# A graph attention layer with routed experts: adjacency products shared by two heads

## The diff under test

An adjacency matmul takes, where it can, the second branch of heads h and h+1 at once: on the lower half of the nodes in even heads, on the upper half in odd heads. The other half of that head then has only mask matmuls. Head h writes PSUM columns 0 to 131 of a node tile and head h+1 columns 99 to 230; VectorE clears the 33 columns that they share once head h is taken out. The tables of four heads are kept in one buffer, prepared two heads ahead; where heads h and h+1 lie at the two ends of it (h = 3, 7, 11) the two are multiplied one by one. adjT holds the byte 240 in place of 112, which as fp8 has the other sign, so the negated copy falls away. There are 12 masks (8 before), one buffer for VectorE's compares (5 before), the halves alternate after 4, 2, 2, 2, 2 and 4 masks, and ScalarE's and VectorE's loops over heads are written out. In head 0 TensorE takes the adjacency products of the upper half ahead of the first mask.

```diff
-    NT, NM = 11, 8
+    NT, NM, NB = 11, 12, 4
...
-        above = [after(f"above{k}", [P, N], U8) for k in range(len(DVE_TILES))]
+        above = after("above", [P, N], U8)
-        tables = [after(f"tables{k}", [P, T, 3 * VC], F16) for k in range(2)]
+        tables = after("tables", [P, NB, T, 2 * VC], F16)
...
+        def linked_heads(h, half):
+            if half == 1 and h in (0, H - 1):
+                return 1
+            return 2 if h % 2 == half else 0
+        def first_column(h, half):
+            return 0 if linked_heads(h, half) else 3 * DC
...
             def evacuate_low(h):
                 wait(act, head_done, h)
                 for half in range(2):
-                    act.wait_ge(head_summed, h * 2 + half + 1)
+                    if half == 0:
+                        act.wait_ge(low_summed, h + 1)
+                    else:
+                        act.wait_ge(mask_used, (h + 1) * T)
...
-                    adj_b[k] = (adj_b[k] + lonely) * EDGE
+                    adj_b[k] = (adj_b[k] + lonely) * LINK
...
             def split(h, k):
...
-                dve.tensor_scalar(tb[:, :, 2 * VC:3 * VC]..., tb[:, :, 0:2 * VC]...[:, :, :, DC:VC], -1.0, None, ALU.mult)
...
             def combine_half(h, half):
...
+                ins = dve.tensor_tensor(both[:, s, :], node_ps[:, s, first:first + VC], both[:, s, :], ALU.add)
+                if linked_heads(h, half) == 2:
+                    ins = dve.memset(node_ps[:, s, 3 * DC:4 * DC], 0.0)
+                ins.then_inc(sums_free, 1)
...
             def compare(d):
+                wait(dve, mask_ready, h * T + DVE_TILES[d - 1] + 1 if d else (h - 1) * T + DVE_TILES[-1] + 1)
...
+                    if h == 0 and j == 3:
+                        values(1)
+                        split(1)
+                    if j == 9 and h + 2 < H:
+                        values(h + 2)
+                    if j == 12 and h + 2 < H:
+                        split(h + 2)
...
+            def linked(h, half, j, n, first):
+                cols = slice(n * P, (n + 1) * P)
+                k, left = h % NB, linked_heads(h, half)
+                if left == 2 and k + 1 < NB:
+                    ins = pe.matmul(node_ps[:, n, DC:7 * DC].rearrange("p (k b c) -> p k b c", k=2, b=3)[:, :, 0:3:2, :],
+                                    adjT[:, j, cols].bitcast(F8),
+                                    tables[:, k:k + 2, j, :].rearrange("p k (b s c) -> p k b s c", b=2, s=2)[:, :, :, 1, :],
+                                    start=first, stop=False, skip_group_check=True)
+                else:
+                    for g in range(left):
+                        ins = pe.matmul(node_ps[:, n, (1 + 3 * g) * DC:(4 + 3 * g) * DC]..., adjT[:, j, cols].bitcast(F8),
+                                  tables[:, (h + g) % NB, j, :]..., start=first and g == 0, stop=False, ...)
+            GROUPS_OF_MASKS = ((0, 4), (4, 2), (6, 2), (8, 2), (10, 2), (12, 4))
...
+                for a, count in GROUPS_OF_MASKS:
+                    for half in range(2):
+                        left = linked_heads(h, half)
+                        for j in range(a, a + count):
+                            if half == 0:
+                                pe.wait_ge(mask_ready, h * T + j + 1)
+                            if j == 0:
+                                pe.wait_ge(sums_free, h * 2 + 1 + half)
+                            for n in halves[half]:
+                                if left and not early:
+                                    linked(h, half, j, n, opens)
+                                ins = above_only(h, half, j, n, opens)
+                            if half == 1:
+                                ins.then_inc(mask_used, 1)
```

More of the change, by code:

```diff
@@ L53 @@
 EDGE = 112.0
+LINK = 240.0
 OFF = 4096
@@ L122, in gnn_moe @@
     XB = 4
-    NT, NM = 11, 8
-    assert len(ACT_TILES) % NT == 0 and T % NM == 0
+    NT, NM, NB = 11, 12, 4
+    assert len(ACT_TILES) == NT
     s1T_dram = nc.dram_tensor("s1T_dram", (H, N), F32, kind="Internal").ap()
@@ L167, in gnn_moe @@
         steep_b = after("steep_b", [P, H, T], F32)
-        steep_now = after("steep_now", [P, 2, T], F32)
         bmax = after("bmax", [P, H], F32)
@@ L196, in gnn_moe @@
         MAIN = cursor[0]
+        value = at(CONST, "value", [P, T, VC], F32)
         adjT = at(MAIN, "adjT", [P, T, N], U8)
-        above = [after(f"above{k}", [P, N], U8) for k in range(len(DVE_TILES))]
         relus = [after(f"relu{k}", [P, N], F8) for k in range(NT)]
-        hid = after("hid", [P, T, H, DC], F32)
-        tables = [after(f"tables{k}", [P, T, 3 * VC], F16) for k in range(2)]
-        value = after("value", [P, T, VC], F32)
+        above = after("above", [P, N], U8)
+        hid = at(start_of["above"] + 3072, "hid", [P, T, H, DC], F32)
+        tables = after("tables", [P, NB, T, 2 * VC], F16)
         both = after("both", [P, T, VC], F32)
@@ L215, in gnn_moe @@
         xn = [after(f"xn{k}", [P, D], F32) for k in range(2)]
-        assert cursor[0] <= start_of["tables0"]
-        slot_init = at(start_of["tables0"], "slot_init", [P, ROW], F32)
+        assert cursor[0] <= start_of["tables"]
+        slot_init = at(start_of["tables"], "slot_init", [P, ROW], F32)
         w_times_a = after("w_times_a", [P, 4, DK, D // 2], F32)
@@ L226, in gnn_moe @@
         HC = D // 2
-        wcat_hi = at(start_of["above0"], "wcat_hi", [P, DK, 2, HC + H], F32R)
+        wcat_hi = at(start_of["relu0"], "wcat_hi", [P, DK, 2, HC + H], F32R)
         wcat_lo = after("wcat_lo", [P, DK, 2, HC + H], F32R)
@@ L260, in gnn_moe @@
         headsT_lo = [at(start_of["w1_2_hi"], "headsT_lo0", [P, DK, P], F32R), after("headsT_lo1", [P, DK, P], F32R)]
-        assert start_of["seq"] <= start_of["wout_hi"] and cursor[0] <= start_of["a_row0"]
+        assert start_of["seq"] <= start_of["wout_hi"] and cursor[0] <= start_of["a_row1"]
         xT_hi = [at(CONST, "xT_hi0", [P, DK, C], F32R), after("xT_hi1", [P, DK, C], F32R)]
@@ L298, in gnn_moe @@
         value_ready, table_ready = sem("value_ready"), sem("table_ready")
-        head_summed, lo_ready, sums_free = sem("head_summed"), sem("lo_ready"), sem("sums_free")
+        low_summed, lo_ready, sums_free = sem("low_summed"), sem("lo_ready"), sem("sums_free")
         head_done = sem("head_done")
@@ L372, in _ @@
             in_pairs(sp, H, 2, H, load_a)
+            sp.wait_ge(table_ready, H)
             sp.dma_start(wout_sb[:], W_out.rearrange("(k p) n -> p k n", p=P)).then_inc(post_in, 16)
             sp.dma_start(bout_bc[:], b_out.rearrange("(o d) -> o d", o=1).broadcast_to([P, D])).then_inc(post_in, 16)
-            sp.wait_ge(head_summed, 2 * H)
+            sp.wait_ge(mask_used, H * T)
             for q in range(ROW_LOADS):
@@ L523, in evacuate_low, with head @@
                 for half in range(2):
-                    act.wait_ge(head_summed, h * 2 + half + 1)
+                    if half == 0:
+                        act.wait_ge(low_summed, h + 1)
+                    else:
+                        act.wait_ge(mask_used, (h + 1) * T)
                     s = slice(half * T // 2, (half + 1) * T // 2)
-                    act.activation(both[:, s, :], node_ps[:, s, VC:2 * VC], ACT.Copy, scale=1.0 / LO).then_inc(lo_ready, 1)
-            def head(h, k):
-                for n, j in enumerate(ACT_TILES):
[L530 to L535, removed]
+                    first = first_column(h, half)
+                    act.activation(both[:, s, :], node_ps[:, s, first + VC:first + 2 * VC], ACT.Copy, scale=1.0 / LO).then_inc(lo_ready, 1)
+            def head(h):
+                k = h % 2
+                act.wait_ge(a_row_in[k], (h // 2 + 1) * 16)
+                for n, j in enumerate(ACT_TILES):
+                    if h > 0:
+                        act.wait_ge(mask_ready, (h - 1) * T + j + 1)
+                    act.activation(relus[n][:], a_row[k][:], ACT.Relu, scale=STEEP, bias=steep_b[:, h, j:j + 1],
                                    saturate=False).then_inc(relu_ready, 1)
-                    if n == 4 and live(h, 1, H):
+                    if n == 4 and h > 0:
                         evacuate_low(h - 1)
[L539 to L543, removed]
+            act.wait_ge(factors_ready, 1)
+            for h in range(H):
+                head(h)
             act.wait_ge(post_in, 32)
@@ L693, in prepare @@
                     steps.done(dve.tensor_scalar(lonely[:, k:k + 1], deg[:, k:k + 1], 0.0, None, ALU.is_equal))
-                    dve.tensor_scalar(adj_b[k][:], adj_b[k][:], lonely[:, k:k + 1], EDGE, ALU.add, ALU.mult).then_inc(adjb_ready, 1)
+                    dve.tensor_scalar(adj_b[k][:], adj_b[k][:], lonely[:, k:k + 1], LINK, ALU.add, ALU.mult).then_inc(adjb_ready, 1)
                 if live(t, 1, T):
@@ L736, in _, with values @@
             steps.done(dve.tensor_tensor(uuV[:], uu[:], rstd[:].unsqueeze(1).unsqueeze(3).broadcast_to([P, H, T, 2]), ALU.mult))
-            def values(h, k):
```

(96 more changed lines are left out.)

## The program it belongs to

```python
x = x + gnn(layernorm(x), adj, W_seq, a1, a2, W_out, b_out)
x = x + ffn(layernorm(x)[None], router_w, w1, w2)[0]

def gnn(x, adj, ...):                       # N = 2048 nodes, H = 16 heads, DH = 32
    seq = (x @ W_seq).reshape(N, H, DH)
    scores = score1[:, :, None] + score2[:, None, :]      # einsum of seq with a1, a2
    scores = leaky_relu(scores, 0.2) + (1.0 - adj)[None] * -65500.0
    attn = softmax(scores, axis=-1)
    hidden = einsum('hij,jhd->ihd', attn, seq).reshape(N, 512)
    return elu(hidden @ W_out + b_out)

def ffn(x, router_w, w1, w2):               # 8 experts, 256 tokens each, hidden size 2048
    ...                                     # top-1 routing, gelu(x w1) w2, scaled by the gate
```

## Baseline

| | us |
|---|---|
| median of 3 runs | 984.54 (983.82 to 986.72) |
| the profiled execution, its own time | 985.49 |
| its span in the profile | 983.8 |
| TensorE busy in the span | 909.3 |
| VectorE busy | 723.0 |
| ScalarE busy | 683.0 |

### One profiled run, no edit

How to read it: one execution, slowest core, us unless ns; L and a number is a source line. 1 busy time by engine, 2 the same in 40 slices (tenths; PEclk the granted TensorE clock), 3 DMA queues, 4 the chain that set the end, 5 groups by cost and what they waited for, 6 DMA issues and landing times.

```text
span 983.8 us, 27661 instructions
## 1 busy us (share of the span) xinstructions
PE 909.3 (92%) x11768; PEld 858.3 (87%) x11768; DVE 723.0 (73%) x1032; ACT 683.0 (69%) x657; POOL 44.9 (5%) x59
## 2 busy tenths in 40 slices
PE   1899389999999999999989974999999999999996
PEld 1899389999999999999978864989989898989895
DVE  6996698999999999999858865738374655555450
ACT  4796598999999999999928765827364544536360
POOL 3000000000000000000000051000000000000000
PEclk9999699999999999999989986999999999999999
DMA  7687211111111111112056164566656465656510
GB/s 269 233 301 268 91 45 45 46 45 46 45 45 45 45 46 45 45 45 99 3 220 236 60 224 152 183 209 206 212 189 237 175 217 191 229 171 222 189 38 13
DMA packets 54195, 133.50 MB, mean 136 GB/s; under 512 B 3890, under 2 KB 3890, under 8 KB 49984
## 3 DMA queue, kind: packets, MB, share of 16 engines
q1 hardware_dynamic: 51536, 124.25, 36.9%
q0 software_dynamic: 2560, 7.75, 2.0%
HBM read 115.69 MB, written 16.97 MB: 135 GB/s over the span
## 4 chain that ended last, share of the span: by engine, by line
PE 87%; DVE 5%; DMA 2%; issue 2%; ACT 1%; POOL 1%; SPq 0%; DVEq 0%; POOLq 0%; ACTq 0%
PE ps L1034 45%; PE ps L1092 24%; PE ps L1096 14%; PE ps L1029 2%; PE ps L1049 1%; DMA a_row<-s1T_dram 1%; PE ps L1115 1%; DVE w_times_a L334 1%; DVE w_score L671 1%; DMA router_sb<-in_L_ffn_router_w_dram 1%; POOL slots_dram L470 0%; DVE x L868 0%; DVE z L855 0%; DVE x L862 0%; PE ps L1072 0%
## 5 line engine op out<-in xcount | busy, mean ns | idle before, releaser
L1092 PE MATMUL ps<-tables,mask 128*128 128x132 f16 x4096 | 377.6, 222 | 15.9 <-DVE mask L810 10.8
L1092 PEld LDWEIGHTS ps<-tables,mask 128*128 128x128 fp8e4 x4096 | 374.6, 99 | 18.5 <-issue 18.1
L1096 PE MATMUL ps<-tables,adjT 128*128 128x66 f16 x4096 | 377.1, 197 | 0.0
L1096 PEld LDWEIGHTS ps<-tables,adjT 128*128 128x128 fp8e4 x4096 | 373.7, 98 | 0.0
L535 ACT ACTIVATE relu<-a_row,steep_now 128x2048 fp8e4<-128x2048 f32 x176 | 334.8, 1989 | 4.7 <-DMA a_row<-s1T_dram 4.7
L980 DVE TENSOR_TENSOR w_lo<-w_raw,w_hi 128x2048 fp32r<-128x2048 f32 x64 | 144.6, 2288 | 42.6 <-ACT w_hi L584 34.7
L614 ACT ACTIVATE h_raw<-ps 128x512 f32<-128x512 f32 x64 | 38.3, 598 | 164.5 <-PE ps L1034 164.5
L1034 PE MATMUL ps<-xT_hi,w_hi 128*128 128x256 f32 x512 | 145.5, 284 | 1.4 <-DVE xT_lo L986 1.4
L1034 PE MATMUL ps<-xT_hi,w_lo 128*128 128x256 f32 x512 | 146.1, 285 | 0.0
L1034 PE MATMUL ps<-xT_lo,w_hi 128*128 128x256 f32 x512 | 145.4, 284 | 0.0
L810 DVE TENSOR_TENSOR mask<-relu,adjT 128x512 int32<-128x512 int32 x176 | 119.1, 684 | 5.6 <-ACT relu L535 3.9
(11 more groups left out here) (159 smaller groups left out, 1172.0 us busy)
## 6 DMA issues: line engine op xcount, KB each, us to landing
w_raw<-in_L_ffn_w_dram SPq DMA_DIRECT2D x64, 1024.0 KB, 5.2
adj_in<-in_adj_dram SPq DMA_DIRECT2D x16, 1024.0 KB, 4.9
a_row<-s1T_dram SPq DMA_DIRECT2D x16, 1024.0 KB, 4.6
slots_dram<-slot_init SPq DMA_DIRECT2D x1, 4128.0 KB, 17.1
slot_rows<-slots_dram SPq DMA_DIRECT2D x16, 258.0 KB, 2.9
x_in<-in_x_dram SPq DMA_DIRECT2D x16, 256.0 KB, 4.9
rows<-in_x_dram SPq DMA_DIRECT2D x4, 1024.0 KB, 8.7
out_dram<-rows SPq DMA_DIRECT2D x16, 256.0 KB
```

The source lines that it names most:

```text
L1092: ins = pe.matmul(node_ps[:, n, 0:2 * VC], masks[j % NM][:, cols].bitcast(F8), tb[:, j, 0:2 * VC], start=(j == 0 and n % 2 == 0), stop=Fal ...
L1096: ins = pe.matmul(node_ps[:, n, 0:2 * VC].rearrange("p (b c) -> p b c", b=2)[:, :, DC:VC], adjT[:, j, cols].bitcast(F8), tb[:, j, 2 * VC:3 ...
```

## Timing with the edit

Faster: a run takes 1.6% less time than it did.

| | before | after |
|---|---|---|
| median of 4 runs, us | 985.47 (983.82 to 986.72) | 970.45 (968.80 to 971.22) |
| ratio to before | | 0.984 (95% interval 0.9828 to 0.9852) |
| span of the profiled execution, us | 983.8 | 969.1 |
| instructions | 27661 | 23808 |
| TensorE matmuls in all | 11768 | 10232 |

What follows compares the result with a forecast made beforehand. The prediction took TensorE to set the head stage's pace, with ScalarE and VectorE close behind. From 985.47 us it took off 10 us for 14 heads and 3 for the last, giving 972 us, between 962 and 985.

Steps and rivals of the forecast that it cites:

- the step that was to bring most of it: Head stage: 1536 adjacency matmuls each serve two heads with 132 columns, taken at the mask matmul's 57 ns.
- the sum: Whole kernel: 10 us less from 14 heads and 3 us from the last; stages before and after unchanged.
- TensorE's sum: Head stage: TensorE's matmul time for 16 heads falls from 374 us to about 356 us, 18 us less.
- the price of a merge: Head stage: one 132-column matmul at 57 ns replaces two of 66 columns at 34 ns each, saving 11 ns.
- ScalarE as the next limit: Head stage: ScalarE needs 22.1 us a head, so TensorE will wait for it; 22.7 us a head taken.
- VectorE's clear: Head stage: VectorE gains a clear of about 0.43 us, loses the negated table and stays near 22 us.
- 10 us from 14 heads at 0.7 us: Head stage: 22.7 us a head with three engines tied together at each head's end, 0.7 us less for 14 heads.
- 3 from the last: Last head: 3 us more gained because it is shorter, part of its products being done ahead.
- The way to the other side: Head stage: strided two-head matmul at some 75 ns gives 28 us back, ending near 994 us; slower had chance 0.14.

## Looking back

### Why the time fell as forecast, and why not for the reason given

The time fell from 985.47 to 970.45 us; forecast were 972 us, between 962 and 985, with a chance of 0.77 for faster. The mechanism named, a shorter TensorE sum in the head stage with ScalarE and VectorE close behind, holds. The price of the step that was to bring most of it, the merging of two heads' matmuls, does not, and 4.5 us came from places that were in no term of the sum.

**The cause of the 15 us.** The main cause is that TensorE needs less time for the matmuls of a head, mostly by their order and by work taken out of the last head, and least by the merging. Taken between the starts of ScalarE's second eviction of a head, with heads counted from 0, 6.35 us come from heads 2 to 14 and 3.9 from the last head; 1.9 come from the first two and 2.6 from behind the heads (14.7 us between the profiled spans).

- *Heads 2 to 14, 0.49 us each.* In the old kernel the profile shows no wait of TensorE's for another engine from 150 to 470 us, and 4.3 us in the new one, so the gain comes out of TensorE's own stream; VectorE's lighter work and the further masks had no such wait to remove. Matmuls of 132 and 66 columns no longer alternate one by one. With nothing changed in the old kernel but that order (eight mask matmuls, then eight adjacency matmuls) these heads became 3.0 us shorter and the kernel 4.0 us faster (ratio 0.9956, 0.9939 to 0.9973). Merging two heads' products into one matmul gives only 1.6 us: with all of them split again the changed kernel took 972.03 us, and these heads 1.6 us more. The 1.7 us between the two runs were not taken apart. With 8 masks in place of 12 these heads lost 2.2 us, so the masks have a part in it; the other grouping of the halves was not tried by itself.
- *The last head, 3.9 us.* The lower half's adjacency products of head 15 are made along with head 14's, so TensorE has 256 x 58.4 + 128 x 31.1 ns = 18.9 us there in place of 23.4. This is a count with the trace's costs; no run changed the last head alone.
- *The first two heads, 1.9 us.* The adjacency work that the last head loses moves one head ahead in every head, and the surplus lands in head 0, whose second eviction starts 2.2 us later (147.44 in place of 145.29 us). Head 1 is then 4.1 us shorter: in the old kernel TensorE waited 3.7 us for the first combine in front of it and then ran at half the clock (0.50 from 146 to 150 us), in the new one it neither waited nor fell (1.00). That the surplus fits into that wait is read from the traces; no run tested it. With the part of head 0's products that is taken ahead of the first mask put back between the masks, the last head ended only 1.1 us later.
- *Behind the heads, 2.6 us.* The first projection began 2.80 us after the start of the last eviction in place of 4.49, since the lower half's heads were ready earlier, and took 3.02 us in place of 5.14, since TensorE's granted clock stayed at 1.00 where it had been 0.50. Of these 3.8 us 1.2 were lost again later (from the end of that projection to the end of the kernel 474.5 us in place of 473.3), which was not taken apart. No run had the heads of one kernel and the clock of the other, but with head 0's products put back between the masks the clock fell and that projection took 4.60 us.

**TensorE's sum: direction right, the price of a merge wrong.** The prediction took 57 ns for 132 columns and 34 ns for 66, so 11 ns saved by each of 1536 merges, 17 of its 18 us. In the traces 132 columns take 58.4 ns, and 66 take 31.1 ns when another of 66 goes before or after: a merge saves 3 to 4 ns. The 34 ns were read from an alternating stream, and part of them belongs to the alternation. By the trace's costs the sum is 5632 x 58.4 + 1024 x 31.1 ns = 361 us, not 356; it falls by 13 us from 374, not 18. The 374 us hold the pauses between heads, too: at the 90.7 ns that a pair takes within a head (1.36 us for fifteen) the old sum is 372 us, and the fall some 11.

The Trainium skill, page "TensorE: Matmul & The Clock Gate", section "Wait — 56ns, not 53.3ns?", states a start-to-start time of columns over 2.4 GHz plus about 2.5 ns. By it, as an estimate, 132 columns take 57.5 ns and 66 take 30.0, and a merge saves the one fixed 2.5 ns. The trace agrees in kind (58.4, 31.1, and about 62 - 58.4 = 3.6 ns for a merge). For an alternating pair the same rule gives, as an estimate, 87.5 ns; the trace has 90.7, and the measurement decides.

**ScalarE as the next limit: right, and of about the right size.** The prediction took 22.7 us a head, 0.45 above its TensorE sum (356 / 16), because ScalarE's 22.1 us would make TensorE wait. It came to 22.99 us, 0.44 above the sum by the trace's costs (361 / 16): the heads were overrated by TensorE's sum, not by the waits. The chain of waits runs through TensorE in one head, ScalarE's eleven tiles in the next and the eviction, combine and clear that start TensorE's third: 45.87 us for two heads, with TensorE waiting 4.3 us in all. Without one of ScalarE's eleven tiles per head heads 2 to 14 became only 1.67 us shorter, and where TensorE starts an odd head the chain went over VectorE: it stands some 0.1 us a head behind ScalarE. VectorE's clear took 0.28 us, where the prediction had 0.43.

**The sum as a whole.** Forecast were 10 us from 14 heads at 0.7 us and 3 from the last. Measured were 6.35 from 13 heads at 0.49, and 3.9 from the last; the heads were overrated. The 1.9 us of the first two heads and the 2.6 us behind the heads were in no term of the sum. The errors cancel, so that the forecast comes within 1.6 us of the time is luck.

**The way to the other side** was a slow strided matmul for two heads, 75 ns. It runs at 58.8 ns, next to 58.4 for the plain one.

### What to carry to other kernels

Price a small matmul from a stream of its own kind, not as the remainder in an alternating one: merging two saved 3 to 4 ns of 62 here, and in heads 2 to 14 reordering the same instructions gave more (3.0 us) than merging them (1.6). When one engine of three at about 22 us a head becomes shorter, follow the chain across two iterations, since the new pace can be a loop through one engine in one head and another in the next (here 45.87 us for two heads). A good part of such a change can lie at the stage's ends, in work moved out of the last iteration into waits of the first; add these terms by themselves.

### What was not expected of the hardware

- A matmul of 132 columns and one of 66 take 90.7 ns in alternation (1.36 us for fifteen pairs), 90 ns in groups of eight (0.72 us), and 89.5 ns by the costs of the two among their own kind (58.4 and 31.1).
- Behind a short lull TensorE's granted clock can fall to one half, and the matmuls behind it are slower. In the kernel before, behind the last head, TensorE's windows read (busy time, matmuls, clock):

```profile
501.00:503.00 2.00, 0.05 (x1) 1.00 0.32 105
503.00:505.00 2.00, 1.86 (x8) 0.54 0.98 339
505.00:507.00 2.00, 1.63 (x4) 0.50 1.00 367
```

and in the kernel after, at the same place:

```profile
489.00:490.00 1.00, 0.59 (x4) 1.00 0.16 16
490.00:491.00 1.00, 0.69 (x5) 1.00 0.62 207
491.00:492.00 1.00, 0.46 (x2) 1.00 1.05 403
```

Before, TensorE was all but idle for 2 us and then ran at 1.2 GHz; after, the lower half's last eviction started 2.78 us ahead of the upper half's (485.96 and 488.74, against 499.50 and 500.88), and TensorE's next work, the transposes ahead of the projection, came sooner. The same window in head 1, in the kernel before, where TensorE had just waited 3.7 us, and then in the kernel after:

```profile
148.00:150.00 2.00, 2.00 (x28) 0.50 0.03 8
```

```profile
148.00:150.00 2.00, 2.00 (x38) 1.00 0.00 0
```

That a lull is what halves the clock is not shown: with head 0's products put back between the masks TensorE was busy 1.28 of the 2 us from 490, and its clock fell to 0.50 all the same.
